# Packed-weight stage: weights and context streamed in pieces, context quantised over three blocks, tiles normalised ahead

**Trace summary.** The page is one execution under the profiler, slowest core; times in us unless marked ns, Lnnn a source line. Parts: engine busy times, 40 slices in busy tenths (PEclk is TensorE's granted clock), DMA queues, the critical chain, the costliest instruction groups (busy, mean ns, idle before and its releaser), DMA issues. The chain is left out here.

```text
span 827.4 us, 11636 instructions
## 1 busy us (share of the span) xinstructions
PE 657.4 (79%) x3397; PEld 306.8 (37%) x3443; DVE 624.0 (75%) x1149; ACT 480.1 (58%) x684; POOL 421.9 (51%) x586
## 2 busy tenths in 40 slices
PE   1699999469975899658986678970689999999997
PEld 0245555124432344223432233430234444444443
DVE  7788888158747484748847598877589999999974
ACT  5488877226664477445665446100367878787874
POOL 4346674344535254433544335565347676767741
PEclk9899999869998899979998899896899999999999
DMA  6467962199023000230004100000100000000001
GB/s 240 124 169 224 282 170 75 54 262 194 1 62 111 31 1 1 79 125 0 1 1 152 52 0 1 0 1 0 51 1 15 27 13 25 13 25 13 26 14 39
DMA packets 19048, 55.29 MB, mean 67 GB/s; under 512 B 2488, under 2 KB 3512, under 8 KB 18360
## 3 DMA queue, kind: packets, MB, share of 16 engines
q1 hardware_dynamic: 13528, 39.49, 15.3%
q0 software_dynamic: 5472, 15.21, 6.9%
HBM read 45.51 MB, written 9.18 MB: 66 GB/s over the span
## 5 line engine op out<-in xcount | busy, mean ns | idle before, releaser
L1015 PE MATMUL s_ps_gu<-s_xt,gu 128*128 128x512 f16 x352 | 139.1, 395 | 20.4 <-DVE s_ps_gu L1148 10.8
L1016 PE MATMUL s_ps_gu<-s_xt,gu 128*128 128x512 f16 x352 | 138.6, 394 | 0.0
L921 ACT ACTIVATE s_ps_gu<-s_ps_gu,gu_ratio 128x512 f32<-128x512 f32 x88 | 58.2, 661 | 44.9 <-PE s_ps_gu L1016 44.9
L1144 DVE TENSOR_TENSOR s_ps_gu<-s_ps_gu,gu_ratio 128x1024 f32<-128x1024 f32 x44 | 54.1, 1230 | 34.9 <-PE s_ps_gu L1016 33.9
L1058 PE MATMUL s_ps_gu<-down_hi,s_hh 128*128 128x512 bf16 x168 | 69.5, 414 | 6.1 <-DVE resid L1234 5.7
L1059 PE MATMUL s_ps_gu<-down_lo,s_hh 128*128 128x512 bf16 x173 | 72.0, 416 | 1.1 <-issue 0.9
L1060 PE MATMUL s_ps_gu<-down_hi,s_hl 128*128 128x512 bf16 x172 | 70.6, 411 | 0.2
L1646 PE MATMUL s_ps_g<-tern,s_xqt 128*128 128x512 fp8e4 x256 | 65.7, 379 | 1.1 <-ACT s_xqt L1562 0.9
L1646 PE MATMUL s_ps_u<-tern,s_xqt 128*128 128x512 fp8e4 x256 | 65.7, 379 | 0.0
L857 POOL CAST s_hh<-s_h 128x512 bf16<-128x512 f32 x44 | 30.0, 681 | 70.0 <-DVE s_h L1157 70.0
L1015 PEld LDWEIGHTS s_ps_gu<-s_xt,gu 128*128 128x128 bf16 x352 | 35.2, 100 | 78.5 <-DVE s_ps_gu L1148 15.4
(11 more groups left out here) (280 smaller groups left out, 1704.1 us busy)
## 6 DMA issues: line engine op xcount, KB each, us to landing
stage<-staged SPq DMA_DIRECT2D x32, 512.0 KB, 4.6
tern<-packed SPq DMA_DIRECT2D x11, 512.0 KB
stage<-ctx_t SPq DMA_DIRECT2D x4, 1024.0 KB, 9.9
out<-resid SPq DMA_DIRECT2D x16, 256.0 KB, 2.0
resid<-x SPq DMA_DIRECT2D x3, 1024.0 KB, 12.3
resid<-rows_after_experts POOLq DMA_DIRECT2D x3, 1024.0 KB, 12.9
tern<-packed SPq DMA_DIRECT2D x8, 352.0 KB
chunk_scale<-scales SPq DMA_DIRECT2D x8, 176.0 KB
```

Of the source, the lines that this page charges most:

```text
L921: act.activation(ps_g[:, f % BANKS, :], ps_g[:, f % BANKS, :], ACT.Copy, scale=core.gu_ratio[:, f, k:k + 1])\
L1015: pe.matmul(bank, core.gu[:, cols], x_hi, start=(k == 0), stop=False, skip_group_check=True)
L1016: return pe.matmul(bank, core.gu[:, cols], x_lo, start=False, stop=True, skip_group_check=True)
L1144: dve.tensor_tensor(ps_gu[:, f % BANKS], ps_gu[:, f % BANKS], ratio, ALU.mult).then_inc(scaled_by_dve, 1)
```

**Old kernel.**

| what | before |
|---|---|
| time, median of 3 runs | 830.98 us (830.03 to 831.91) |
| the profiled execution: its time, its span | 829.15 us, 827.4 us |
| granted TensorE clock, mean | 0.932 of full speed |
| TensorE matmul busy | 657.4 us, 79% |
| VectorE busy | 624.0 us, 75% |
| ScalarE busy | 480.1 us, 58% |
| GpSimd busy | 421.9 us, 51% |
| load of one piece, 512 KB (`stage<-staged`, 32 of them), issue to landing | 4.6 us, median |

**Task.**

```python
# 1: experts chosen by token id
x = x + tanh(g_xattn[0]) * experts(layernorm(x), ids, ctx, ctx, ctx)
# 2: FP4 weights, 1408 hidden features, a scale for each group of 128 inputs
gate, up = split(layernorm(x) @ dequant_fp4(gate_up).T)
y = (silu(gate) * up) @ dequant_fp4(down).T
x = x + tanh(g_ffn[0]) * y / sqrt(mean(y * y) + 1e-6)
# 3: operands rounded to FP8 with one scale each: 448 / max|.|
x = x + tanh(g_xattn[1]) * (fp8(layernorm(x)) @ fp8(ctx))
# 4: weights rounded to -1, 0, 1 by mean|w|, activations to 8-bit integers by row
ws = mean(abs(w)) + 1e-5;  wq = clip(round(w / ws), -1, 1)
x = x + tanh(g_ffn[1]) * qlinear(silu(qlinear(x, w_gate)) * qlinear(x, w_up), w_down)
```

**Patch.** The first ternary matrix, the two others and the context are loaded in pieces of 1024 columns through five slots, once for the sum (or the maximum) and once more for the rounding. Four of a matrix's eight sums move into the hidden phase, after its feature tiles 1, 3, 5 and 7. The context's maxima go to the first block and its quantising to blocks 1, 2 and 3. Tiles of the next block get two buffers of `xn`, `xh` and `xl`. Of rounding and clamping, the clamp now comes after ScalarE's pass and reads BF16. GpSimd does the last subtraction of a context piece whole, where it shared it with VectorE. A tile's reach (the largest distance from its mean) is taken by GpSimd's subtraction and one reduction, where two reductions took the largest and the smallest entry. The inverse deviations are made for four tiles at once.

```diff
+SLOTS2 = 5
+SUM_AFTER = (1, 3, 5, 7)
+LARGEST_IN_HIDDEN = ((0, 1, 2, 3), (), (), ())
+LARGEST_BEFORE = ((4, 5), (), (), ())
+LARGEST_AFTER = ((6, 7), (), (), ())
+QUANTISED = (((), ()), ((0,), (1,)), ((2,), (3,)), ((4, 5), (6, 7)))
...
-    xn = sb("s2_xn", [P, D], F32)
-    xh = sb("s2_xh", [P, D], F16)
-    xl = sb("s2_xl", [P, D], F16)
+    xh = sb("s2_xh", [P, 2, D], F16)
+    xl = sb("s2_xl", [P, 2, D], F16)
...
+    xn = sg
...
     @block.sync
...
-            for p in range(PIECES):
-                cols = slice(p * PIECE, (p + 1) * PIECE)
-                sp.wait_ge(piece_left, PIECES * b + p + 1)
-                sp.dma_start(core.stage[:, cols], staged[b + 1, :, cols]).then_inc(staged_in[p // 2], 16)
+        for i, (kind, matrix, p) in enumerate(LOADS):
+            if i >= SLOTS2:
+                before = LOADS[i - SLOTS2]
+                if before[0] == "sum":
+                    sp.wait_ge(abs_done, by_sum[before])
+                else:
+                    sp.wait_ge(piece_left, by_vector[before])
+            sp.dma_start(slots[i % SLOTS2], staged[matrix, :, p * PIECE:(p + 1) * PIECE]).then_inc(staged_in[i % SLOTS2], 16)
...
     def _(pool):
...
         def context(p):
-            pool.wait_ge(quant, 4 * p + 4)
-            pool.tensor_tensor(quantised(p, 1), scaled[:, PIECE // 2:], magic[:, PIECE // 2:], ALU.subtract)\
-                .then_inc(half_quantised, 1)
+            pool.wait_ge(quant, 3 * p + 3)
+            pool.tensor_tensor(quantised(p), scaled, magic, ALU.subtract).then_inc(piece_quantised, 1)
...
     def _(act):
...
+                if not last and k == KT - 1 and f in SUM_AFTER:
+                    sum_part(b, SUM_AFTER.index(f))
...
-            if not last:
-                for part in range(BT):
-                    sum_part(b, part)
-            for t in range(BT - 1):
-                square(BT * b + t)
-                if last:
-                    continue
-                evacuate(b, t)
-                high(b, t + 1)
-                for p in range(PIECES)[3 * t:3 * t + 3]:
-                    keep_signs(b, p)
-            if not last:
-                evacuate(b, BT - 1)
...
+            high(b, 0)
+            high(b, 1)
+            sum_part(b, 4)
+            sum_part(b, 5)
+            square(BT * b)
+            evacuate(b, 0)
+            sum_part(b, 6)
+            sum_part(b, 7)
+            high(b, 2)
...
     def _(dve):
...
         def normalise(b, t):
             n = BT * (b + 1) + t
             dve.wait_ge(rs_done, b + 3)
-            if n > BT:
-                dve.wait_ge(xl_done, n - BT)
-            normalise_into(xn[:], n, t)
+            if t > 1:
+                dve.wait_ge(xl_done, n - BT - 1)
+            else:
+                dve.wait_ge(h_done, F2 * (b + 1))
+            normalise_into(xn[:, t % 2, :], n, t)
...
-            all_parts(b, ALU.add, BT * (b + 1), BT)
+            normalise(b, 0)
+            normalise(b, 1)
+            for p in LARGEST_BEFORE[b]:
+                largest_part(p)
+            for p in QUANTISED[b][0]:
+                context(b, p)
             mean_square(BT * b)
             finish(BT * b)
-            normalise(b, 1)
+            normalise(b, 2)
+            all_sums(b)
             threshold(b)
-            for p in range(3):
-                ternary(b, p)
+            round_piece(b, 0)
+            reach(BT * b)
+            round_piece(b, 1)
+            clamp(b, 0)
+            round_piece(b, 2)
+            clamp(b, 1)
             mean_square(BT * b + 1)
             finish(BT * b + 1)
-            normalise(b, 2)
...
```

More of the change, by code:

```diff
@@ L50 @@
 CH = I4 // D
-MAXIMA_READY = 6
-PREPARED = 12
+MAXIMA_READY = 3
+PREPARED = 9
 XS = 2.0 ** 11
@@ L733, in stage2 @@
     scaled, magic = rounded[:, 0, :], rounded[:, 1, :]
+    slots = [core.stage[:, MAT // 2 + i * PIECE:MAT // 2 + (i + 1) * PIECE] for i in range(SLOTS2 - 1)] + [last_slot[:]]
     ps_gu = scope.enter_context(nc.psum_tensor("s2_ps_gu", [P, BANKS, 2, BLOCK], F32))
@@ L762, in stage2, with landed @@
     act_scalings, dve_scalings = ({step: i + 1 for i, step in enumerate(steps)} for steps in (by_act, by_dve))
+    LOADS = []
+    for b in range(BLOCKS):
+        if b < BLOCKS - 1:
+            LOADS += [("sum", b, p) for p in range(EARLY_SUMS)]
+        LOADS += [("largest", CONTEXT, p) for p in LARGEST_IN_HIDDEN[b]]
+        LOADS += [("quantise", CONTEXT, p) for p in QUANTISED[b][0]]
+        if b < BLOCKS - 1:
+            LOADS += [("sum", b, p) for p in range(EARLY_SUMS, PIECES)]
+        LOADS += [("largest", CONTEXT, p) for p in LARGEST_BEFORE[b]]
+        if b < BLOCKS - 1:
+            LOADS += [("round", b, p) for p in range(PIECES)]
+        LOADS += [("largest", CONTEXT, p) for p in LARGEST_AFTER[b]]
+        LOADS += [("quantise", CONTEXT, p) for p in QUANTISED[b][1]]
+    load_at = {load: i for i, load in enumerate(LOADS)}
+    by_sum = {load: i + 1 for i, load in enumerate(of for of in LOADS if of[0] == "sum")}
+    by_vector = {load: i + 1 for i, load in enumerate(of for of in LOADS if of[0] != "sum")}
+    def landed(engine, load):
+        i = load_at[load]
+        engine.wait_ge(staged_in[i % SLOTS2], 16 * (i // SLOTS2 + 1))
+        return slots[i % SLOTS2]
     x_in = sem("x_in")
@@ L766, in stage2 @@
     rows_in = [None] + [sem(f"rows_in{b}") for b in range(1, BLOCKS)]
-    staged_in = [sem(f"staged_in{f}") for f in range(BT)]
+    staged_in = [sem(f"staged_in{i}") for i in range(SLOTS2)]
     g_mm, u_mm = sem("g_mm"), sem("u_mm")
@@ L805, in stage2, with quantised @@
     limit_done = sem("limit_done")
-    rounding = sem("rounding")
     piece_left = sem("piece_left")
-    rounded_done = sem("rounded_done")
+    whole_done = sem("whole_done")
     piece_done = sem("piece_done")
     quant = sem("quant")
-    half_quantised = sem("half_quantised")
+    piece_quantised = sem("piece_quantised")
     x2_step = sem("x2_step")
     block = scope.enter_context(nc.Block())
-    def quantised(p, half):
-        return core.stage[:, 0:MAT // 2].bitcast(BF16)[:, p * PIECE + half * PIECE // 2:p * PIECE + (half + 1) * PIECE // 2]
+    def quantised(p):
+        return core.stage[:, 0:MAT // 2].bitcast(BF16)[:, p * PIECE:(p + 1) * PIECE]
     @block.sync
@@ L887, in _ @@
                 rms(BT * b - 1)
+                centre(BT * b - 1)
             for f in range(F2):
-                if not last and f == BT + 1:
+                if not last and f == BT + 2:
                     guess(b + 2)
                 hidden(b, f)
[L892 to L895, removed]
+                if b > 0 and f == 1:
+                    deviations(b - 1)
+            if not last:
+                low(b, 0)
+                low(b, 1)
+            for p in QUANTISED[b][0]:
+                context(p)
             for t in range(BT - 1):
                 rms(BT * b + t)
+                centre(BT * b + t)
+                if not last and t < 2:
+                    low(b, t + 2)
                 if last:
-                    for p in range(IN_HIDDEN, PIECES)[2 * t:2 * t + 2]:
+                    for p in QUANTISED[b][1][t:t + 1]:
                         context(p)
-                else:
-                    low(b, t + 1)
+            if not last:
+                for p in QUANTISED[b][1]:
+                    context(p)
         rms(NT - 1)
+        centre(NT - 1)
+        deviations(BLOCKS - 1)
     @block.scalar
@@ L909, in high @@
             act.wait_ge(xn_done, n + 1)
-            act.wait_ge(xt_mm, n)
-            act.activation(xh[:], xn[:], ACT.Copy).then_inc(xh_done, 1)
+            if t > 1:
+                act.wait_ge(xt_mm, n - 1)
+            act.activation(xh[:, t % 2, :], xn[:, t % 2, :], ACT.Copy).then_inc(xh_done, 1)
         def evacuate(b, t):
@@ L935, in gate, with sum_part @@
                 .then_inc(sg_done, 1)
[L937 to L944, removed]
+        def sum_part(b, p):
+            piece = landed(act, ("sum", b, p))
+            n = PIECES * b + p
+            if n > 0:
+                act.wait_ge(abs_done, n)
+            if p == 0 and b > 0:
+                act.wait_ge(sumsq_done, BT * b)
+                act.wait_ge(all_abs_done, b)
+            if p == 6:
+                act.wait_ge(sumsq_done, BT * b + 1)
+            act.activation(junk[:], piece, ACT.Abs, accum_out=part_abs[:, p:p + 1]).then_inc(abs_done, 1)
         def keep_signs(b, p):
             n = PIECES * b + p
-            act.wait_ge(rounded_done, n + 1)
-            act.activation(core.tern[:, b, p * PIECE:(p + 1) * PIECE], rounded[:, p % 2, :], ACT.Identity,
-                           bias=core.const[:, 5:6], saturate=False).then_inc(piece_done, 1)
+            act.wait_ge(piece_left, by_vector["round", b, p])
+            if n > 1:
+                act.wait_ge(piece_done, n - 1)
+            act.activation(whole[:, p % 2, :], rounded[:, p % 2, :], ACT.Identity, bias=core.const[:, 5:6])\
+                .then_inc(whole_done, 1)
         def square(n):
```

(108 more changed lines are left out.)

187 lines of the change are left out of this document (92 added, 95 removed).

**After the run.** Run time went down by 4.0%.

The kernel takes 797.75 us (median of four runs, 797.05 to 798.64), against 831.32 us before in the same session: a ratio of 0.960 (95% interval 0.958 to 0.962), 33.6 us less. The profiled execution spans 795.3 us. The time lies within 5 us of the predicted 802 us and inside the range; the account behind the 802 did not hold, as the experiments show.

A forecast was written before the change was run, and what follows sets the result against it. The prediction took TensorE's waits between blocks in the packed-weight stage as the bound, with few gaps inside hidden phases. It summed 831 - 32 (tiles ahead) - 5 (context) + 8 (sums) = 802 us, range 784 to 824.

The forecast's parts named there:

- tiles ahead take 32 of TensorE's 44.2 us: Between blocks, normalising tiles ahead ends TensorE's 44.2 us wait for a normalised tile's low half, less 12 us: minus 32 us.
- 12 of the 44.2 us left as a new wait at the next blocks' first scalings: At each next block's first scalings: VectorE's list between blocks, nearly as long as TensorE's, leaves 12 us of new wait.
- Minus 5 us for the context moved out of the last block: At the end (21.7 us diagonal wait) and in the last hidden phase, fewer context pieces and maxima: minus 5 us.
- Plus 8 us for sums in the hidden phases: In three hidden phases: four ScalarE sums each, 12 in all at 0.7 us, cost about 8 us.
- The way to slower: Every matrix read twice: VectorE waits 4.6 us at a third of 24 rounding pieces, 37 us, ending near 839 us.

**Why the time came out inside the range, and why the account behind it was wrong.**

The main cause is VectorE's and GpSimd's work, in two pieces. The first is a lighter finish of a tile and a new order of rounding. The lighter finish takes one VectorE reduction, after a GpSimd subtraction, where two reductions and a copy stood; it has one operation less in the root, and GpSimd makes the inverse deviations of four tiles at once. The kernel before, given only these two parts, took 808.8 us, 21.8 us less than its 830.7 (17.9 us of it from the finish alone, 812.75 us). How the 17.9 us divide among the finish's own parts is not shown. The second is the context moved out of the last block: with it put back, everything else as changed, the kernel took 808.2 us, 10.4 us more than the 797.75 us with all parts. The two add up to 32.2 of the 33.6 us measured. That leaves about 1 us for streaming, early sums and the tiles ahead together, beyond the context's move that streaming allows.

*The step that failed: tiles ahead take 32 of TensorE's 44.2 us.* They take none of the time. Two buffers and the new order alone, on the kernel before, gave 831.5 us against 831.0: the three gaps between blocks (from a block's last gate or up product to the next block's first) got 3.9 us shorter in all, the hidden phases (a block's gate and up products) 5.2 us longer. The old order put back into the changed kernel gave 794.8 us, 2.9 us less: gaps 2.8 us longer, the last three hidden phases 6.6 us shorter. I had read a wait as its price. TensorE did wait 44.2 us for the low half of a normalised tile; but between two blocks VectorE, ScalarE and GpSimd go through three rounds of one chain (mean square, power, root, residual, next tile, three pieces to ternary), and TensorE resumes after the third whatever it waits for in between. With tiles ahead it waits 22.2 us for ScalarE's copy of the fourth tile and 16.1 us for the sum of magnitudes. Taking the first of these away, by putting the copy ahead of two ScalarE passes, won 7.7 us: then VectorE's next scaling followed its last piece without a pause.

*The step that was missing: the finish itself.* The prediction passed over it as a detail. Before, a mean square came every 12.0 to 12.4 us in the gap. In one round of the second gap VectorE spent 1.45 us ahead of the next tile's normalising on two reductions, a copy and one more operation in the root (one reduction, 0.67 us, now comes later in the round), and GpSimd made seven operations on one column, 4.5 us, ahead of the next tile's split, where one subtraction of 2.0 us now stands. With the lighter finish alone the rounds came every 11.3 us, and the fourth tile's finish, which falls into the next block, held TensorE for 1.04 instead of 2.38 us. The gap and the next block's hidden phase both got shorter. Part of the second is the clock, as told below.

*12 of the 44.2 us left as a new wait at the next blocks' first scalings.* That VectorE's list between blocks would end last was right: with ScalarE's copy put earlier, VectorE's first scaling followed its list without a pause. But the trace names the wait by ScalarE's copy, and the waits in the gaps came to 38.3 us (the copy and the sum), not 12. The three gaps went from 46.4 to 46.7 us to 40.7 to 41.1, about 17 us, of which the order of the tiles is worth 2.8 us, by what putting it back cost them.

*A term that the prediction left out: TensorE's granted clock.* It has two levels, and at the lower one products start 0.43 us apart instead of 0.22. In the changed kernel TensorE's last wait in a gap, 7.3 to 7.7 us, ends at the next hidden phase's first product, and the phase starts at the lower level: by the trace's clock the last three phases have 3.3, 4.8 and 5.7 us of it (granted clock 0.97, 0.95 and 0.94). With the old order of the tiles they have 0.1, 0.0 and 0.2 us (1.00 each). Half of the difference is 1.6, 2.4 and 2.7 us (estimate: at half the clock half the time is lost), and the phases are 1.6, 2.4 and 2.7 us shorter. So the tiles ahead win 3 to 4 us in the gaps and lose as much or more to the clock. The same term is in the lighter finish's 17.9 us: its second and third hidden phases run at 1.00 where the kernel before, after a wait of 2.38 us early in each, has 3.4 us at the lower level, about 1.7 us each by the same estimate.

*Minus 5 us for the context moved out of the last block.* Mis-sized. From its first scaling to the diagonal the last block went from 111.95 to 89.62 us, 22.3 us. VectorE was busy for 92.75 us of it before and 60.02 after. It slowed that hidden phase, which took 60.4 us to its last product where the two before it took 49.3: TensorE waited 10.9 us there for VectorE's scalings, and 1.0 us in the changed kernel, whose phase takes 48.0. About 2 us of the difference are the clock's (10.2 us at the lower level before, 5.7 after; half of the difference, an estimate). I counted the pieces and not these waits. For where the pieces went the prediction had only the 12 us of the new wait, which it laid to VectorE's longer list; the other three blocks do get 12.3 us shorter when the context is put back.

*Plus 8 us for sums in the hidden phases.* Right in kind, smaller in size: moving them out made these phases 1.5 to 2.2 us shorter each, 5.3 us in all. The kernel as a whole then took 802.9 us, since the gaps grew by more. The size of a pass matters: four sums of 2048 columns in a phase, added to the kernel before with its tiles ahead, made it 5.0 to 5.7 us longer.

*The way to slower*, VectorE waiting 4.6 us for a third of the pieces to land, did not come about: one wait of 4.3 us for a piece is all that VectorE shows, with 56.27 MB on the loading queue where 39.49 MB were.

So 802 us came out of 32 us that the tiles ahead did not win, and 22 us of finish and rounding and a larger share of the context that the prediction did not see. The errors nearly cancelled, so the number was luck; the total alone would have passed for a proof.

**What to carry to other kernels.**

When an engine waits many times in a stretch, ask what ends the stretch, not what ends each wait: reordering moved 44 us of waits from one instruction to another, won 3 to 4 us between the blocks and nothing in the time, while 1.5 us of VectorE work and 2.5 us of GpSimd work less ahead of each next tile won 18 us. Test a part alone on the old kernel and undo it on the new one; either can be clouded by a side effect, as here by a ScalarE copy ahead of the sums and by the granted clock of the stretch behind, so compare the clock of each stretch before its length is laid to the edit. Work moved out of a stretch must be charged where it lands: the context won 23 us at the end and cost 12 elsewhere.

**What the runs showed of the hardware.**

A GpSimd operation on one column has no fixed price. In the kernel before, GpSimd made seven operations on one column after each tile. The last of them (`x_rs`, 128x1, once per tile) took from 189 to 1184 ns, 650 ns in the median; the same operation on four columns, once per block, took 198 to 200 ns after. In all 16 cases the length goes with what VectorE was doing. In 12 it had begun an operation on the SBUF buffer `s_rounded` just before, and GpSimd's ended 0.05 us after VectorE's; the four at 189 ns came while VectorE scaled PSUM or stood idle. So all seven together took 4.5 us between two blocks (347.98 to 352.46 us) and 2.2 us behind a block's fourth tile (379.09 to 381.25 us). Two of the 16, in the kernel before:

```profile
351.77 0.69 DVE L1179 TENSOR_SCALAR s_rounded<-s_rounded 128x1024 f32<-128x1024 f32 x1
351.86 0.65 POOL L692 TENSOR_TENSOR x_rs<-s_single 128x1 f32<-128x1 f32 x1
```

```profile
539.41 1.23 DVE L1219 SCALAR_TENSOR_TENSOR s_rounded<-s_rounded 128x1024 f32<-128x1024 f32 x1
539.49 1.18 POOL L692 TENSOR_TENSOR x_rs<-s_single 128x1 f32<-128x1 f32 x1
```

VectorE shows the other side: the scaling of a context piece takes 0.75 us alone and 1.60 us while GpSimd splits two tiles from 324.30 to 327.28 us, as the kernel after has it:

```profile
324.67 1.60 DVE L1300 TENSOR_SCALAR s_rounded<-stage,c_scale 128x1024 f32<-128x1024 f32 x1
326.30 1.53 DVE L1302 TENSOR_SCALAR s_rounded<-s_rounded 128x1024 int32<-128x1024 int32 x1
327.87 0.69 DVE L1304 TENSOR_SCALAR s_rounded<-s_rounded 128x1024 f32<-128x1024 f32 x1
```

The third operation, after GpSimd's end, is back at 0.69 us. The Trainium skill, page "SBUF — State Buffer", section "SBUF: two separate sides", states that GpSimd shares a port pair with those VectorE operations that run in a 2-port performance mode or have two SBUF inputs, as an exclusive lock: whichever starts first gets the pair for the whole instruction, and the other fully blocks. The trace agrees in the lengths and in the order: the operation that began second ended just behind the first on GpSimd (0.05 us), and took 1.60 instead of 0.75 us on VectorE. In which mode VectorE's one-input operations ran, no run here shows.
